# A two-layer graph network: second bias copied into the sum banks by ACT, edge masks kept in memory, block inputs side by side

### What does this kernel compute?

```python
def rgcn_layer(x, src, dst, edge_type, W, root, bias):
    N, d = x.shape
    xj = x[src]
    out0 = x @ root + bias
    def body(out, inputs):
        r, Wr = inputs
        mask = (edge_type == r).astype(x.dtype)
        s = segment_sum(xj * mask[:, None], dst, num_segments=N)
        cnt = segment_sum(mask, dst, num_segments=N)
        h = s / maximum(cnt, 1.0)[:, None]
        hb = h.reshape(N, 64, d // 64)
        return (out + einsum('nbi,bio->nbo', hb, Wr).reshape(N, d), None)
    out, _ = scan(body, out0, (arange(R), W))
    return out

# x (100000, 256) f32; src, dst, edge_type_16 (25000,), dst sorted; 16 relations
h = maximum(layernorm(x), 0.0)
h = relu(rgcn_layer(h, src, dst, edge_type_16, W1, root1, bias1))
x = x + rgcn_layer(h, src, dst, edge_type_16, W2, root2, bias2)
```

### What was edited?

The second bias is no longer added by two matmuls per group. It is loaded once into SBUF, repeated in all partitions, and ACT copies it into the two OUT banks before layer two's matmuls, which accumulate on it. Two matmuls at the start open the banks once. The masks of a pair, computed in the edges' layer one, are stored to memory (128 KB) and loaded in layer two, where the spreading matmul and the DVE comparison go. The product is laid out with the four inputs of a block next to each other, and half and msg on POOL add elements of such a group of four.

```diff
@@ setup
+        bias2_rows = sb("bias2_rows", [P, 2 * D])
+                    for a in range(2):
+                        sp.dma_start(bias2_rows[:, a * D:(a + 1) * D], bias2.partition_broadcast(P)).then_inc(consts_in, 16)
-                            pdo(G.tensor_copy(w_r[:, :].rearrange("p (i b o) -> p i b o", o=DB, i=DB),
-                                             whole[:, :].rearrange("p (b i o) -> p i b o", o=DB, i=DB)))
+                            pdo(G.tensor_copy(w_r[:, :].rearrange("p (b o i) -> p b o i", o=DB, i=DB),
+                                             whole[:, :].rearrange("p (b i o) -> p b o i", o=DB, i=DB)))
@@ sync
+                def store_masks(e, er):
+                    waits(sp, "sp", (masks_ready, e + 1), (masks_stored, 16 * e))
+                    sp.dma_start(mask_rows(e), same_dst[:, er % 2, :, :].rearrange("p u q -> p (u q)")).then_inc(masks_stored, 16)
+                def load_masks(e, er):
+                    waits(sp, "sp", (agg_done, 2 * e - 2), (masks_loaded, 16 * (e - PAIRS)))
+                    sp.dma_start(same_dst[:, er % 2, :, :].rearrange("p u q -> p (u q)"), mask_rows(e - PAIRS)).then_inc(masks_loaded, 16)
@@ def step (sync)
+                        store_masks(g - 1, r - 1)
                         store_psrc(g - 1)
...
+                    if layer == 2 and has_pair(g):
+                        load_masks(e, er)
@@ def message (gpsimd)
+                    four = prod[:, u, :].rearrange("p (n i) -> p n i", i=DB)
-                    G.tensor_tensor(half[:, :], prod[:, u, 0:2 * D], prod[:, u, 2 * D:4 * D], op=ALU.add)
+                    G.tensor_tensor(half[:, :, :], four[:, :, 0:2], four[:, :, 2:4], op=ALU.add)
-                    G.tensor_tensor(msg[:, er % 2, u, :], half[:, 0:D], half[:, D:2 * D], op=ALU.add)
+                    G.tensor_tensor(msg[:, er % 2, u, :].unsqueeze(2), half[:, :, 0:1], half[:, :, 1:2], op=ALU.add)
@@ def product (vector)
-                    V.tensor_tensor(prod[:, u, :].rearrange("p (i b o) -> p i b o", o=DB, i=DB),
-                                    psum[3][:, :].rearrange("p (i b o) -> p i b o", o=DB, i=DB),
-                                    h.unsqueeze(3).broadcast_to([P, DB, B, DB]), op=ALU.mult)
+                    V.tensor_tensor(prod[:, u, :].rearrange("p (b o i) -> p b o i", o=DB, i=DB),
+                                    psum[3][:, :].rearrange("p (b o i) -> p b o i", o=DB, i=DB),
+                                    h.unsqueeze(2).broadcast_to([P, B, DB, DB]), op=ALU.mult)
@@ def step (vector)
-                    if has_pair(g):
+                    if layer == 1:
                         masks(e, er)
@@ scalar
+                def put_bias2(g):
+                    waits(act, "act", (res_ready, g), (out_opened, 1))
+                    for a in range(2):
+                        last = A(OUT[a][:, :], bias2_rows[:, :], ACT.Copy)
+                    last.then_inc(bias2_ready, 1)
@@ def step (scalar)
                         save_sums(e - 2, er - 2, 1, layer)
+                    if has_nodes(g):
+                        put_bias2(g)
                     if not known(g) or g + 2 < GROUPS:
                         node_std(g + 2)
@@ tensor
-                def bias_two():
+                def open_out():
                     for a in range(2):
-                        mm(OUT[a][:, :], ones[:, 0:P], bias2_parts[:, :], start=True, stop=False, skip_group_check=True)
+                        last = mm(OUT[a][:, :], ones[:, 0:P], bias2_parts[:, :], start=True, stop=True)
+                    last.then_inc(out_opened, 1)
@@ def step (tensor)
-                        waits(pe, "pe", (res_ready, g))
-                        bias_two()
-                        waits(pe, "pe", (o1_hi_ready, g + 1))
+                        waits(pe, "pe", (bias2_ready, g + 1), (o1_hi_ready, g + 1))
                         layer_two(0)
...
-                    if has_pair(g):
+                    if layer == 1:
                         spread_dst(e, er)
```

More of the change, by code:

```diff
@@ L67, in build @@
         sum1 = scratch("sum1", [EP + 1, D])
+        edge_masks = scratch("edge_masks", [PAIRS * P, 2 * P])
         sum2 = scratch("sum2", [EP, D])
@@ L247, in _ @@
                     sp.wait_ge(table_out, 32)
-                    sp.wait_ge(consts_in, 15 * 16)
+                    sp.wait_ge(consts_in, 17 * 16)
                 @block.gpsimd
@@ L280, in _ @@
                     pool.wait_ge(pool_consts, 2)
-                    pool.wait_ge(consts_in, 15 * 16)
+                    pool.wait_ge(consts_in, 17 * 16)
                     for dest, whole, n in ((w_parts[0], w_f[0], W), (w_parts[1], w_f[1], W), (bias1_parts, b_f[0], 2 * D),
@@ L467, in _ @@
                     dve.sem_inc(kinds_ready, 1)
-                    dve.wait_ge(consts_in, 15 * 16)
+                    dve.wait_ge(consts_in, 17 * 16)
                     for whole, hi, lo in ((root1_sb, root1_hi, root1_lo), (root2_sb, root2_hi, root2_lo)):
@@ L545, in build @@
         table_read, sum1_gathered = sem("table_read"), sem("sum1_gathered")
+        out_opened, bias2_ready = sem("out_opened"), sem("bias2_ready")
+        masks_stored, masks_loaded = sem("masks_stored"), sem("masks_loaded")
         xe = sb("xe", [P, 2, 2, D])
@@ L558, in build @@
         prod = sb("prod", [P, 2, W])
-        half = sb("half", [P, W // 2])
+        half = sb("half", [P, D, 2])
         msg = sb("msg", [P, 2, 2, D])
@@ L644, in store_psrc, with mask_rows @@
                     sp.dma_start(pair_rows(p_src, e), psrc_out[:, :, :]).then_inc(psrc_stored, 16)
+                def mask_rows(e):
+                    return edge_masks[bass.ds(e * P, P), :]
+                def store_masks(e, er):
[4 more added lines that the diff above has]
+                    sp.dma_start(same_dst[:, er % 2, :, :].rearrange("p u q -> p (u q)"), mask_rows(e - PAIRS)).then_inc(masks_loaded, 16)
                 for g in range(3):
@@ L662, in step @@
                         store_sums(e - 2, er - 2, layer)
+                    if layer == 2 and has_pair(g):
+                        load_masks(e, er)
                     if known(g) and g == PAIRS:
-                        waits(sp, "sp", (psrc_stored, 16 * PAIRS))
+                        waits(sp, "sp", (psrc_stored, 16 * PAIRS), (masks_stored, 16 * PAIRS))
                         load_psrc(PAIRS, PAIRS)
@@ L685, in step @@
                             waits(sp, "sp", (carry_done, carried_to(2 * e - 1, layer)))
-                        waits(sp, "sp", (masks_ready, e), (h_ready, e), (wexp_done, 2 * e))
+                        waits(sp, "sp", (masks_ready, e) if layer == 1 else (h_ready, e), (h_ready, e), (wexp_done, 2 * e))
                         waits(sp, "sp", (table_scattered, 32 * e) if layer == 1 else (table_read, 32 * (e - PAIRS)),
@@ L712, in message @@
                 def message(e, er, u):
+                    four = prod[:, u, :].rearrange("p (n i) -> p n i", i=DB)
                     waits(pool, "pool", (prod_done, 2 * e + u + 1), (msg_ready, 2 * e + u))
-                    G.tensor_tensor(half[:, :], prod[:, u, 0:2 * D], prod[:, u, 2 * D:4 * D], op=ALU.add).then_inc(half_ready, 1)
+                    G.tensor_tensor(half[:, :, :], four[:, :, 0:2], four[:, :, 2:4], op=ALU.add).then_inc(half_ready, 1)
                     waits(pool, "pool", (half_ready, 2 * e + u + 1), (agg_done, 2 * e + u - 3))
-                    G.tensor_tensor(msg[:, er % 2, u, :], half[:, 0:D], half[:, D:2 * D], op=ALU.add).then_inc(msg_ready, 1)
+                    G.tensor_tensor(msg[:, er % 2, u, :].unsqueeze(2), half[:, :, 0:1], half[:, :, 1:2], op=ALU.add).then_inc(msg_ready, 1)
                 def gather_x(e, er):
@@ L810, in product @@
                 def product(e, u):
-                    h = h_scaled[:, u, :].rearrange("p (b i) -> p i b", i=DB)
+                    h = h_scaled[:, u, :].rearrange("p (b i) -> p b i", i=DB)
                     waits(dve, "dve", (wexp_done, 2 * e + u + 1), (h_ready, e + 1), (half_ready, 2 * e + u - 1))
-                    V.tensor_tensor(prod[:, u, :].rearrange("p (i b o) -> p i b o", o=DB, i=DB),
-                                    psum[3][:, :].rearrange("p (i b o) -> p i b o", o=DB, i=DB),
-                                    h.unsqueeze(3).broadcast_to([P, DB, B, DB]), op=ALU.mult).then_inc(prod_done, 1)
+                    V.tensor_tensor(prod[:, u, :].rearrange("p (b o i) -> p b o i", o=DB, i=DB),
+                                    psum[3][:, :].rearrange("p (b o i) -> p b o i", o=DB, i=DB),
+                                    h.unsqueeze(2).broadcast_to([P, B, DB, DB]), op=ALU.mult).then_inc(prod_done, 1)
                 def carry(e, er, u):
@@ L827, in masks @@
                 def masks(e, er):
-                    waits(dve, "dve", (dst_spread, e + 1), (agg_done, 2 * e - 2))
+                    waits(dve, "dve", (dst_spread, e + 1), (agg_done, 2 * e - 2), (masks_stored, 16 * (e - 1)))
                     for u in range(2):
```

(10 more changed lines are left out.)

### Where does the old version spend its time?

How to read it: one execution, slowest core, us unless ns; L and a number is a source line. 1 busy time by engine, 2 the same in 40 slices (tenths; PEclk the granted TensorE clock), 3 DMA queues, 4 the chain that set the end, 5 groups by cost and what they waited for, 6 DMA issues and landing times. The chain is left out here.

```text
span 3042.4 us, 68061 instructions
## 1 busy us (share of the span) xinstructions
PE 2661.7 (87%) x15844; PEld 2058.5 (68%) x16089; DVE 2262.7 (74%) x3605; ACT 1683.1 (55%) x3431; POOL 2203.1 (72%) x2209
## 2 busy tenths in 40 slices
PE   0199999999999999997999999989998968888886
PEld 0177777777777777775666666666666648888886
DVE  6677777777777777775888788878887856666665
ACT  0166666666666666664555555545555536666664
POOL 7366666666666666665888888888888868888886
PEclk9999999999999999998999999999999979999999
DMA  0344444444444444444666566655555545555553
GB/s 20 101 147 150 148 148 148 148 152 151 148 149 150 151 151 151 151 145 130 175 172 176 167 172 172 172 167 170 171 169 171 171 126 185 186 188 186 188 186 129
DMA packets 333159, 474.54 MB, mean 156 GB/s; under 512 B 72742, under 2 KB 263569, under 8 KB 332714
## 3 DMA queue, kind: packets, MB, share of 16 engines
q1 hardware_dynamic: 264114, 374.12, 37.0%
q0 software_dynamic: 68992, 99.82, 13.6%
HBM read 265.45 MB, written 209.94 MB: 156 GB/s over the span
## 5 line engine op out<-in xcount | busy, mean ns | idle before, releaser
L715 POOL TENSOR_TENSOR half<-prod 128x512 f32<-128x512 f32 x392 | 503.7, 1285 | 299.3 <-DVE prod L814 274.7
L814 DVE TENSOR_TENSOR prod<-banks,h_scaled 128x1024 f32<-128x1024 f32 x392 | 477.6, 1218 | 258.1 <-PE banks L1045 171.5
L912 ACT ACTIVATE hn<-x_sb,nnmr,nrstd 128x256 f32<-128x256 f32 x784 | 406.7, 598 | 0.8 <-DVE nnmr L801 0.8
L939 ACT ACTIVATE sums<-banks 128x256 f32<-128x256 f32 x392 | 148.7, 379 | 397.7 <-DVE msg L823 389.8
L718 POOL TENSOR_TENSOR msg<-half 128x256 f32<-128x256 f32 x392 | 287.6, 734 | 98.3 <-POOL half L715 95.1
L748 POOL DMA_INDIRECT h1in<-sum,idx_sum x196 | 305.7, 1560 | 54.4 <-issue 49.3
L1064 PE MATMUL banks<-msg,same_dst 128*128 128x256 f32 x784 | 255.3, 407 | 82.9 <-DVE same_dst L831 72.7
L846 DVE SCALAR_TENSOR_TENSOR o1T_lo<-banks,o1T_hi 128x1024 fp32r<-128x1024 f32 x196 | 240.0, 1224 | 96.5 <-ACT o1T_hi L931 96.5
L1025 PE MATMUL banks<-hT_hi,root_hi 128*128 128x512 f32 x784 | 284.0, 443 | 1.1 <-DVE hT_lo L838 1.1
L786 DVE BATCH_NORM_STATS2 nbn<-x_sb 128x6 f32<-128x512 f32 x392 | 259.9, 704 | 19.4 <-DMA x_sb<-in_x 13.5
L724 POOL DMA_INDIRECT xe<-in_x,ecol x196 | 192.0, 979 | 102.3 <-issue 61.5
(11 more groups left out here) (172 smaller groups left out, 6186.4 us busy)
## 6 DMA issues: line engine op xcount, KB each, us to landing
x_sb<-in_x SPq DMA_DIRECT2D x196, 512.0 KB
out<-x_sb SPq DMA_DIRECT2D x196, 512.0 KB
sum<-sums SPq DMA_DIRECT2D x196, 256.0 KB
p_src<-psrc_out SPq DMA_DIRECT2D x98, 256.0 KB
h1in<-p_src SPq DMA_DIRECT2D x98, 256.0 KB
s1d<-sum SPq DMA_DIRECT2D x98, 256.0 KB, 2.9
s2d<-sum SPq DMA_DIRECT2D x98, 256.0 KB
etab<-edge_table SPq DMA_DIRECT2D x196, 32.0 KB
```

Source lines behind the costliest of these rows:

```text
L715: G.tensor_tensor(half[:, :], prod[:, u, 0:2 * D], prod[:, u, 2 * D:4 * D], op=ALU.add).then_inc(half_ready, 1)
L814: V.tensor_tensor(prod[:, u, :].rearrange("p (i b o) -> p i b o", o=DB, i=DB), psum[3][:, :].rearrange("p (i b o) -> p i b o", o=DB, i=DB) ...
L912: last = A(hn[:, q, :], x_sb[:, r % 4, q, :], ACT.Relu, scale=nrstd[:, q:q + 1], bias=nnmr[:, q:q + 1])
```

### How fast was the old version?

| what | before |
|---|---|
| median of 3 runs | 3044.44 us (3043.97 to 3047.14) |
| profiled execution, its own time | 3044.13 us |
| its span | 3042.4 us |
| PE busy | 2661.7 us (87%) |
| PE weight loads (PEld) | 2058.5 us (68%) |
| DVE busy | 2262.7 us (74%) |
| ACT busy | 1683.1 us (55%) |
| POOL busy | 2203.1 us (72%) |
| HBM read, written | 265.45 MB, 209.94 MB |

### Did it help?

Change in run time: -1.6%.

The change made the kernel faster: 2997.93 us median (2992.65 to 3000.53, 4 runs) against 3045.52 us before (3043.97 to 3047.14, 4 runs), ratio 0.9841 with a 95% interval of 0.9824 to 0.9859. The prediction of 3046 us (3018 to 3086) missed it.

What follows compares the result with a forecast made beforehand. The prediction took POOL's instruction list to bound layer two and ACT's order to pace layer one after o1T_hi. From 3044 us, layer one 0 to +5, layer two 0 and setup +1 gave 3046 us, range 3018 to 3086.

Steps and rivals of the forecast that it cites:

- POOL sets the step in layer two: Layer two: POOL's unchanged instruction list takes 10.96 us per step, so time freed on PE and DVE becomes idle: 0 us.
- I expect the same speed: POOL's half (1.27 us) and msg (0.74 us), reading runs of two and every second element, cost the same as before.
- rival of additions 10% dearer: Layer two on POOL: strided operands cost 10%, 0.4 us in each of 98 steps, about 3085 us; slower had chance 0.36.
- layer-one term: Layer one, bias matmuls off PE, copies on ACT: -5 to +15 us over 98 steps, 0 to +5 in the sum.
- a gap that stays: PE in layer one: 0.14 us between o1T_hi's end and layer two's matmuls, which could start at most about 0.1 us sooner.
- price on ACT: Layer one: two bias copies, estimated 1.1 to 1.3 us, ahead of nstd's 1.06 us idle: absorbed, or 0.2 us too long.
- Setup: Work outside the layer steps: +1 us in the sum.

### Why was the prediction wrong?

The prediction was 3046 us, no change beyond noise, with a range of 3018 to 3086 us; measured were 2998 us against 3045.5.

**What was right: POOL sets the step in layer two.** It had been read from POOL's timeline: no wait before half, only gaps of 0.2 to 0.3 us, 10.96 us from one step to the next. With the bias by ACT and the stored masks but the old layout, PE and DVE had less to do in layer two, the step stayed at 11.0 us and the kernel took 3036.73 us against 3047.35; with POOL's additions made slower by 0.70 us a step the step rose by 0.63 us and the kernel took 3105.86 us against 3045.47. With the masks stored and loaded alone it took 3048.89 us against 3047.35 (ratio 1.0005, 0.9996 to 1.0015).

**The step that failed: "I expect the same speed" for the additions on POOL.** This is the main cause of the measured outcome. With the block inputs side by side the addition of 512 elements takes 1046 ns instead of 1287, that of 256 elements 612 ns instead of 736, 0.73 us less in each layer-two step, on the engine that sets it. The new layout alone took the kernel to 3020.22 us against 3047.35 (ratio 0.9912, 0.9896 to 0.9929), with the step in layer one unchanged and that in layer two down from 10.97 to 10.74 us. The prediction had thought only of the stride as a price, on the slow side, and had asked nothing of the contiguous form, whose two operands lie 2 KB (half) and 1 KB (msg) apart. That distance was the price: long contiguous runs with the second operand 2 elements and 1 element behind the first gave 1049 and 613 ns and 3020.36 us against 3045.47 without any new layout. With the strided shapes and the second operand in another tile the additions took 1520 and 852 ns. Its rival of additions 10% dearer had the right engine and the wrong sign: the two together became 18% cheaper.

**The layer-one term was mis-sized, and its reason was wrong.** The prediction said that the bias matmuls mostly fill a gap that stays. It allowed layer two's matmuls at most 0.1 us of an earlier start, which over 98 steps is 10 us, yet wrote -5 to +15 us (minus is faster) and entered 0 to +5 us in its sum. The gap of 0.14 us that it read between the end of o1T_hi and layer two's matmuls was not empty: the profile has one bias matmul in it, started at 903.93 after o1T_hi had ended at 903.89, and in all 48 steps looked at it starts after that end. So PE was late and the bias matmuls held the others back. Measured with the bias copied by ACT alone: 12.55 to 12.40 us a step, some 15 us in all (3033.30 us against 3047.35, ratio 0.9955, 0.9938 to 0.9971), with layer two unchanged. The matmuls started 0.064 us sooner after o1T_hi, and the work behind them another 0.084 us sooner. The price on ACT was read rightly: the two copies take 1.11 us and fit ahead of nstd, whose wait of 1.06 us they fill. It is nothing at the end, since what starts o1T_hi is estd behind DVE's edge statistics, and that link stays at 0.203 us. Setup was put at +1 us; the main loop's first o1T_lo starts 2.8 us later.

**Where the rest of POOL's gain went.** Of 0.73 us a step 0.32 us reached the time; POOL's idle time in layer two rose by 0.4 us a step. With the layout alone POOL waits for DVE's product (about 20 us in 700) and for its own gathers (9 us); with the DVE compare, the spreading matmul and the bias matmuls gone as well, 6 us of these are left, other gaps grow in part, and the step falls on from 10.74 to 10.65 us, about 9 us in all. So the three parts aren't additive: alone they change the layer-two step by -0.23 us (layout), +0.02 us (bias) and +0.05 us (masks), together by -0.32 us. The times say the same, at the edge of their intervals: the product of the ratios is 0.9912 x 0.9955 x 1.0005 = 0.9872, that of the whole 0.9841. Whether it is the masks or the bias that helps there wasn't tried apart.

The 0.4 us that is left can be placed in the trace of the kernel after (1600 to 2300 us, worked out from POOL's rows and the landings). The idle time before the first of a step's two gathers of sums (h1in) rises from 0.21 to 0.47 us. In 32 of 66 steps that gather starts 0.91 to 0.93 us after its second index read has landed, whether POOL had been idle for 0.36 or for 1.06 us: there the landing is what it waits for. In the other 34 the idle time is 0.33 to 0.34 us, for a reason that stays open. Before the change the gather came at least 2.95 us after that landing. The read itself takes longer to land, 4.7 us (median) against 2.5, and why isn't shown. The other 0.13 us a step are three waits of 3.8 to 4.4 us before an index read, where there were two of 1.8 to 1.9 us; their cause stays open. No run isolated any of these.

### What carries over to other kernels?

When an engine's own list of instructions sets a stage, ask of each of its instructions what could make it cheaper as well as dearer, and of a two-operand addition on POOL in particular how far apart its operands lie. Work taken from engines that wait is worth nothing until the one that sets the pace gets faster; then it can be worth something, so test parts together with the main one and not only alone. Before calling work hidden in a wait, read its own row: if it starts after the awaited tile is there, as the bias matmul did by 0.04 us, the engine is the late one and taking the work out shortens the loop.

### What did the runs show of the hardware?

The time of a two-operand float32 addition on POOL depends on where the second operand lies. With operands next to each other the stride made no difference (1049 and 1046 ns); with operands far apart that wasn't tried, since the last row differs from the one above it in shape and in place.

| second operand (512, 256 elements) | shape | 512 elements | 256 elements |
|---|---|---|---|
| 2 and 1 elements behind the first | long runs | 1049 ns | 613 ns |
| 2 and 1 elements behind the first | runs of two, every second | 1046 ns | 612 ns |
| 512 and 256 elements behind the first | long runs | 1287 ns | 736 ns |
| in another tile (zeros) | runs of two, every second | 1520 ns | 852 ns |

From 256 to 512 elements this grows by 1.7, 1.7, 2.2 and 2.6 ns per element; in the first three rows the distance doubles along with the length. What it is about the distance (its size, the two addresses against each other) stays open; four cases don't tell.

The Trainium skill, in GPSIMD Engine Reference, section 3.1, gives about 2.6 cycles per element for a tensor_tensor and calls it the floor of two inputs that take turns at the read port. At the 1.2 GHz with which that section converts, that is an estimated 2.2 ns. The trace agrees for the kernel before, at (1287 - 736) / 256 = 2.2 ns per element; it doesn't for operands next to each other, at (1046 - 612) / 256 = 1.7 ns. The measurement decides: in these shapes it is no floor.
